# Two graph convolutions: root products moved beside the segment sums, and a dense stage with the middle features on the partitions

**Profile.** The page is one execution under the profiler, slowest core; times in us unless marked ns, Lnnn a source line. Parts: engine busy times, 40 slices in busy tenths (PEclk is TensorE's granted clock), DMA queues, the critical chain, the costliest instruction groups (busy, mean ns, idle before and its releaser), DMA issues. The chain is left out here.

```text
span 3527.1 us, 49553 instructions
## 1 busy us (share of the span) xinstructions
PE 2726.8 (77%) x7754; PEld 1487.7 (42%) x7755; DVE 1754.1 (50%) x4727; ACT 528.2 (15%) x1914; POOL 2145.9 (61%) x2210
## 2 busy tenths in 40 slices
PE   2999788787875999980587787799798887569980
PEld 1444333333364666650233333344333333346650
DVE  8678455555453222214455555432555555543338
ACT  1444100000030222220000000011000000102220
POOL 3777577777676777775577777400677777214430
PEclk9999755666566999995566657699556657559995
DMA  2100133334412111112434443300333334321113
GB/s 66 39 2 2 58 127 125 128 125 138 107 44 75 34 33 34 33 27 75 153 116 129 128 128 116 80 16 18 104 104 105 104 104 129 61 102 63 62 56 108
DMA packets 136908, 287.68 MB, mean 82 GB/s; under 512 B 48929, under 2 KB 79243, under 8 KB 133398
## 3 DMA queue, kind: packets, MB, share of 16 engines
q0 software_dynamic: 95072, 205.14, 20.8%
q1 hardware_dynamic: 35062, 75.17, 5.9%
q10 hardware_dynamic: 6720, 6.77, 0.6%
HBM read 248.34 MB, written 38.58 MB: 81 GB/s over the span
## 5 line engine op out<-in xcount | busy, mean ns | idle before, releaser
L663 PE MATMUL bank<-seg_table_G,seg_table_hot 128*128 128x258 f32 x2640 | 1370.3, 634 | 473.8 <-DMA seg_table_G<-table,seg_table_idx 363.4
L573 POOL DMA_INDIRECT seg_table_G<-table,seg_table_idx x1320 | 1252.8, 949 | 697.3 <-issue 329.9
L663 PEld LDWEIGHTS bank<-seg_table_G,seg_table_hot 128*128 128x128 f32 x2640 | 614.7, 282 | 1229.2 <-DVE wbuf L612 627.9
L605 DVE TENSOR_SCALAR seg_table_hot<-iota_row,seg_table_wl 128x128 f32<-128x128 f32 x1320 | 486.7, 369 | 498.6 <-PE bank L663 347.2
L612 DVE TENSOR_TENSOR wbuf<-wbuf,bank 128x258 f32 x1320 | 559.3, 424 | 280.5 <-PE bank L663 271.1
L193 POOL DMA_INDIRECT records<-rec,pos_dst x416 | 405.5, 975 | 126.8 <-issue 126.8
L999 PE MATMUL bank<-wbuf,ff_hT 128*128 x1408 | 326.4, 381 | 8.0 <-ACT ff_hT L1032 3.5
L343 PE MATMUL bank<-wbuf 128*128 128x440 f32 x768 | 292.8, 543 | 48.9 <-ACT wbuf L317 48.9
L981 PE MATMUL bank<-wbuf,ff_xT 128*128 x704 | 327.9, 601 | 2.4 <-DVE ff_xT L1045 1.5
L193 POOL DMA_INDIRECT records<-wbuf x224 | 254.6, 1137 | 115.5 <-issue 69.2
L648 ACT COPY seg_table_idx<-seg_table_recs 128x4 int32 (+1 forms) x330 | 64.9, 197 | 1591.3 <-DMA seg_table_G<-table,seg_table_idx 1526.8
(11 more groups left out here) (216 smaller groups left out, 1745.9 us busy)
## 6 DMA issues: line engine op xcount, KB each, us to landing
seg_table_G<-table,seg_table_idx POOLq DMA_INDIRECT x1320, 2.7
wbuf<-in_m_w SPq DMA_DIRECT2D x8, 2048.0 KB, 8.7
wbuf<-in_m_w SPq DMA_DIRECT2D x16, 1024.0 KB, 13.8
slots_y<-ff_y SPq DMA_DIRECT2D x56, 128.0 KB, 1.7
records<-rec,pos_dst POOLq DMA_INDIRECT x416, 2.1
table<-wbuf SPq DMA_DIRECT2D x2, 3200.0 KB, 10.9
tokens_x<-wbuf ACTq DMA_DIRECT2D x10, 640.0 KB, 3.3
cb_Y<-tokens_y SPq DMA_DIRECT2D x5, 1280.0 KB, 6.0
```

Source lines behind the costliest of these rows:

```text
L573: pool.indirect_dma_start(G[:, b, 0:D], None, table[:, :], bass.IndirectOffsetOnAxis(idx[:, b // 4, b % 4:b % 4 + 1], 0))\
L605: dve.tensor_scalar(hot[:, b, :], iota_row[:, 0:P], wl[:, b, 1:2], wl[:, b, 0:1], ALU.is_equal, ALU.mult).then_inc(s_hot, 1)
L663: pe.matmul(banks[b][:, 0:AW], hot[:, b, :], G[:, b, :], start=True, stop=True)\
```

**Old kernel.**

- median of 3 runs: 3526.7 us (3526.18 to 3531.13)
- profiled execution: 3528.89 us, span 3527.1 us
- TensorE (PE) busy: 2726.8 us (77%)
- GpSimd (POOL) busy: 2145.9 us (61%)
- VectorE (DVE) busy: 1754.1 us (50%)
- ScalarE (ACT) busy: 528.2 us (15%)
- mean granted TensorE clock: 0.743

**Computes.**

```python
def sage_conv(x, edge_index, Wl, bl, Wr):
    src, dst = (edge_index[0], edge_index[1])
    msg = x[src]
    agg = jax.ops.segment_sum(msg, dst, num_segments=N_NODES)
    cnt = jax.ops.segment_sum(jnp.ones((edge_index.shape[1],), x.dtype), dst, num_segments=N_NODES)
    agg = agg / jnp.maximum(cnt, 1.0)[:, None]
    return agg @ Wl.T + bl + x @ Wr.T
h = sage_conv(x, edge_index, W1l, b1l, W1r)     # 256 -> 512; x here is the layernorm of the residual
h = jax.nn.relu(h)
out = sage_conv(h, edge_index, W2l, b2l, W2r)   # 512 -> 256
x = x + out
```

**Change tried.** Each node tile's product with W1r (two transposes and eight matmuls of 128 columns) is computed in the second segment sum, and its product with W2r (four matmuls of 256 columns) in the third: `turns` calls the two halves of a side job in between the turns of 8 edge tiles, in program order on VectorE, ScalarE and TensorE. The segment sum's products then use 4 banks, the side job the others. The dense stage keeps the middle features on the partitions: W1l is the stationary operand for 4 node tiles at once, the W1r product is added from SBUF, and the hidden tile needs no transpose. Only 4 experts of the last layer are loaded in the second segment sum, and 8 in the routing phase after the third.

```diff
-        def segment_sum(which, table, extra_sp):
+        def segment_sum(which, table, extra_sp, counted, side=None):
+
+            WIDE = AW if counted else D
+            RES = 8 if side is None else 4
...
+                aside = side(ctx, sem) if side is not None else None
+
+                def turns(eng, turn, beside=None):
+                    turn(0)
+                    if beside is None:
+                        with eng.Fori(1, ET // UN) as t:
+                            turn(t)
+                        return
+                    turn(1)
+                    beside[0](0)
+                    turn(2)
+                    beside[1](0)
+                    with eng.Fori(1, NB) as r:
+                        turn(r * 2 + 1)
+                        beside[0](r)
+                        turn(r * 2 + 2)
+                        beside[1](r)
+                    with eng.Fori(2 * NB + 1, ET // UN) as t:
+                        turn(t)
+
...
-                        dve.tensor_scalar(hot[:, b, :], iota_row[:, 0:P], wl[:, b, 1:2], wl[:, b, 0:1],
-                                          ALU.is_equal, ALU.mult).then_inc(s_hot, 1)
+                        if which == 0:
+                            dve.tensor_scalar(hot[:, b, :], iota_row[:, 0:P], wl[:, b, 1:2], wl[:, b, 0:1],
+                                              ALU.is_equal, ALU.mult).then_inc(s_hot, 1)
+                        else:
+                            dve.tensor_scalar(hot[:, b, :], iota_row[:, 0:P], wl[:, b, 1:2], None,
+                                              ALU.is_equal).then_inc(s_hot, 1)
...
-                        a = acc[:, ds(blk * AW, AW)]
-                        dve.tensor_tensor(a, a, banks[b][:, 0:AW], ALU.add).then_inc(s_acc, 1)
+                        a = acc[:, ds(blk * AW, WIDE)]
+                        dve.tensor_tensor(a, a, banks[b % RES][:, 0:WIDE], ALU.add).then_inc(s_acc, 1)
...
+                    turns(dve, lambda t: turn(t, isinstance(t, int) and t == 0), aside and aside[0](dve))
...
+                    turns(act, turn, aside and aside[1](act))
...
-                            at_least(pe, s_acc, (t - 1) * UN + (b + 1))
-                            pe.matmul(banks[b][:, 0:AW], hot[:, b, :], G[:, b, :], start=True, stop=True)\
+                            at_least(pe, s_acc, t * UN + (b + 1 - RES))
+                            pe.matmul(banks[b % RES][:, 0:WIDE], hot[:, b, :], G[:, b, 0:WIDE], start=True, stop=True)\
                                 .then_inc(s_seg, 1)
...
+                    turns(pe, turn, aside and aside[2](pe))
...
-        SAGE_AT = (HEAD[1] - 2) * MOE[1]["PER"]
+        MID_AT = KEEP * MOE[1]["PER"]
...
         def load_phase7(sp, sem, s_seg):
-            for to, w in ((W1[:, 0:2, :], g_w1l), (W1[:, 2:4, :], g_w1r), (W2, g_w2)):
+            for to, w in ((W1[:, 2:4, :], g_w1r), (W1[:, 0:2, :], g_w1l), (W2, g_w2)):
                 sp.dma_start(to, w).then_inc(s_sage, 16)
             experts_early(sp, sem, s_seg)
             sp.wait_ge(s_sage, 48)
...
+        def root_side(ctx, sem):
+            x_in = sb(ctx, "root_x", [P, D])
+            xT = sb(ctx, "root_xT", [P, 2 * P])
+            s_in, s_tp, s_tc, s_mm, s_out = (sem(f"root_{k}") for k in ("in", "tp", "tc", "mm", "out"))
+
+            def on_dve(dve):
+                def row(r):
+                    at_least(dve, s_tp, r)
+                    dve.tensor_scalar(x_in[:, :], rows(resid, r), stats[:, ds(r, 1), 0], stats[:, ds(r, 1), 1],
+                                      ALU.subtract, ALU.mult).then_inc(s_in, 1)
+                return row, lambda r: None
+
+            def on_act(act):
+                def turned(r):
+                    act.wait_ge(s_tp, r + 1)
+                    at_least(act, s_mm, r)
+                    act.copy(xT[:, :], banks[4][:, 0:2 * P]).then_inc(s_tc, 1)
+
+                def result(r):
+                    act.wait_ge(s_mm, r + 1)
+                    act.copy(mid[:, :, ds(r * P, P)], banks[5][:, :].rearrange("p (j n) -> p j n", j=4))\
+                        .then_inc(s_out, 1)
+                return turned, result
+
+            def on_pe(pe):
+                def turn_row(r):
+                    if isinstance(r, int):
+                        pe.wait_ge(s_sage, 48)
+                    pe.wait_ge(s_in, r + 1)
+                    at_least(pe, s_tc, r)
+                    for k in range(2):
+                        mm = pe.transpose(banks[4][:, k * P:(k + 1) * P], x_in[:, k * P:(k + 1) * P], ident[:, :])
+                    mm.then_inc(s_tp, 1)
+
+                def root(r):
+                    pe.wait_ge(s_tc, r + 1)
+                    at_least(pe, s_out, r)
+                    for j in range(4):
+                        for k in range(2):
+                            mm = pe.matmul(banks[5][:, j * P:(j + 1) * P], W1[:, 2 + k, j * P:(j + 1) * P],
+                                           xT[:, k * P:(k + 1) * P], start=(k == 0), stop=(k == 1))
+                    mm.then_inc(s_mm, 1)
+                return turn_row, root
+
+            return on_dve, on_act, on_pe
+
+        segment_sum(1, tab[1], load_phase7, True, root_side)
...
+            FOUR = 4
+            parts = [range(a, min(a + FOUR, NB)) for a in range(0, NB, FOUR)]
...
                 def turn_rows(t):
-                    pe.wait_ge(s_in, t * 2 + 2)
-                    at_least(pe, s_tc, t)
+                    pe.wait_ge(s_in, t + 1)
+                    at_least(pe, s_tc, t - 1)
+                    for q in range(2):
+                        mm = pe.transpose(banks[t % 2][:, q * P:(q + 1) * P], mx[:, t % 2, q * P:(q + 1) * P],
+                                          ident[:, :])
+                    mm.then_inc(s_tp, 1)
+
+                def first_layer(g, j):
+                    n = len(parts[g]) * P
+                    if j == 0:
+                        pe.wait_ge(s_tc, parts[g][-1] + 1)
+                    at_least(pe, s_sum, (g - 1) * 4 + j + 1)
+                    for q in range(2):
+                        mm = pe.matmul(banks[2 + j][:, 0:n], W1[:, q, j * P:(j + 1) * P], mxT[:, g % 2, q, 0:n],
+                                       start=(q == 0), stop=(q == 1))
+                    mm.then_inc(s_m1, 1)
+
+                def second_layer(g, t):
+                    pe.wait_ge(s_ht, g * 4 + 4)
+                    at_least(pe, s_z, t - 1)
                     for q in range(4):
-                        mm = pe.transpose(banks[0][:, q * P:(q + 1) * P],
-                                          mx[:, q // 2, (q % 2) * P:(q % 2 + 1) * P], ident[:, :])
-                    mm.then_inc(s_tp, 1)
-
-                def first_layer(t):
-                    pe.wait_ge(s_tc, t + 1)
-                    at_least(pe, s_h, t)
-                    for q in range(4):
-                        mm = pe.matmul(banks[1][:, :], mxT[:, q, :], W1[:, q, :], start=(q == 0), stop=(q == 3))
-                    mm.then_inc(s_m1, 1)
-
-                def turn_hidden(t):
-                    pe.wait_ge(s_h, t + 1)
-                    at_least(pe, s_ht, t)
-                    for q in range(4):
-                        mm = pe.transpose(banks[2][:, q * P:(q + 1) * P], h[:, q * P:(q + 1) * P], ident[:, :])
-                    mm.then_inc(s_th, 1)
-
-                def second_layer(t):
-                    pe.wait_ge(s_ht, t + 1)
-                    at_least(pe, s_z, t * 2)
-                    for q in range(4):
-                        mm = pe.matmul(banks[3][:, :], hT[:, q, :], W2[:, q, :], start=(q == 0), stop=(q == 3))
+                        mm = pe.matmul(banks[6 + t % 2][:, 0:D], mid[:, q, t * P:(t + 1) * P], W2[:, q, 0:D],
+                                       start=(q == 0), stop=(q == 3))
                     mm.then_inc(s_m2, 1)
 
-
-                turn_rows(0)
-                first_layer(0)
-                turn_rows(1)
-                turn_hidden(0)
-                with pe.Fori(1, NB - 1) as t:
-                    first_layer(t)
-                    turn_rows(t + 1)
-                    second_layer(t - 1)
-                    turn_hidden(t)
-                first_layer(NB - 1)
-                second_layer(NB - 2)
-                turn_hidden(NB - 1)
-                second_layer(NB - 1)
+                for t in parts[0]:
+                    turn_rows(t)
+                for g in range(len(parts)):
+                    ahead = list(parts[g + 1]) if g + 1 < len(parts) else []
+                    for j in range(4):
+                        first_layer(g, j)
+                        if ahead:
+                            turn_rows(ahead.pop(0))
+                    if g > 0:
+                        for t in parts[g - 1]:
+                            second_layer(g - 1, t)
+                for t in parts[-1]:
+                    second_layer(len(parts) - 1, t)
...
                 def copy_rows(t):
+                    g, b = divmod(t, FOUR)
...
```

(167 more changed lines are left out.)

**Outcome.** New time over old: 1.0528, so slower.

The changed kernel takes 3713.16 us (median of 4 runs, 3710.66 to 3719.48) against 3527.15 us (median of 4 runs): 5.3% slower, ratio 1.0528 with a 95% interval of 1.0510 to 1.0546. The profiled execution's span grew from 3527.1 to 3708.9 us, by 181.8 us. The starts of the first and the last gather of each segment sum cut both spans into stages. Each row gives the number of gathers, their shortest, median and longest duration in ns, and the first and last start in us; an indented row gives GpSimd's idle time in us and the number of waits that this releaser ended.

The account below looks back on a forecast made before the run. TensorE was taken to bound the dense stage and GpSimd's gathers to pace the segment sum. 3527 - 95 (dense stage) + 237 (stops) + 13 (third sum) + 5 (expert loading) = 3687 us, range 3605 to 3755.

Parts of the forecast that it names:

- The dense stage saves 95 us, on the critical path: Dense stage: loses half of both layers' passes and six of eight transposes, falling from about 192 to 97 us, nothing overlapping it.
- ScalarE, waiting in order, lets GpSimd run dry twice in two turns: Second sum: ScalarE waits for transposes, then root product, behind the turn's matmuls; late indices stop GpSimd twice per two turns.
- Stops of 4 and 5.5 us, 237 us in all: Second sum: GpSimd's stops estimated at 4 and 5.5 us, 9.5 us a pair, over 25 pairs 237 us added.
- The third sum hides its side work, 13 us: Third sum: ScalarE never waits for its own turn's matmuls and the ring hides VectorE's wait; 13 us added.
- Loading 8 experts in the routing phase costs 5 us: Routing phase after the third sum: loading 8 experts there adds 5 us.
- The other side, 3442 us if ScalarE's waits end before GpSimd has used up its indices: Both sums: side work would be hidden, 3527 - 95 + 10, about 3442 us; a faster kernel was given 0.07.

**Why the time rose by 186 us, and where the prediction was off.**

The main cause: in the second segment sum ScalarE waits, in program order, for side work that TensorE does only after the products of the current turn (8 edge tiles), and so issues the next turn's gather indices too late. GpSimd, which paces the sum at one gather in 1.25 us, runs out of indices and stops 50 times, for 4.85 and 7.05 us in turn, 282 us beyond the usual gaps. The dense stage gave back only 105 us of that. With nothing changed but the place of ScalarE's two side copies, one turn later, the kernel took 3425.5 us instead of 3713.2. With the wait alone, no side work at all, put into the kernel before, it took 3746.0 instead of 3528.1 us.

- *The dense stage saves 95 us, on the critical path.* Right in kind, 10 us too small: the stretch from the second sum's last gather to the third's first fell from 223.4 to 118.5 us, 104.9 us. The forecast put the stage at 192 us before, from a steady tile of 7.7 us, and at 97 after. TensorE was busy 204.3 us in that stretch, 7.3 of them for the last products of the sum, so it was 197; after the change 103.2 less 7.2, or 96. Most of the other 3.9 us lies at the stage's first VectorE instruction, which had waited 4.36 us, last for the bias load, and now waits 0.88. The pieces named for the saving don't give 95 us either: half of the two layers' 182.0 us is 91, and six of eight transposes are 23 us more by their groups (15.5 and 15.1 us before). The groups of the stage did fall by 108.4 us (212.6 to 104.2), but TensorE's busy time by 101, since the groups' times overlap.
- *ScalarE, waiting in order, lets GpSimd run dry twice in two turns.* Right, and it is what decides the sign. In the changed kernel's trace an index copy starts at 2200.59 us that needs only the first four gathers of the turn before it (the fourth starts at 2190.64 and lands some 2.7 us later, by the median); it came behind a side copy that ScalarE had waited 13.60 us for. The Trainium skill's page "PSUM — Partial Sum Buffer", section "Engine vs sequencer instructions", says that the queues of ScalarE, VectorE and GpSimd are strict FIFO; the trace agrees. One reading under this step was off: in the kernel before, index copies are not what GpSimd waits for within the sum (3 waits, 39.9 us, 38.7 of them ahead of the first gather). In the changed kernel they are (51 waits, 336.1 us).
- *Stops of 4 and 5.5 us, 237 us in all.* This is the term that was mis-sized: beyond the usual gap they are 4.55 and 6.75 us, 282 us. By its pieces (landing, two passes, transposes or 16 passes, copies) the forecast's 9.5 us a pair is the idle time from one gather's end to the next one's start, and that was 11.9 us. One piece was left out: GpSimd's next gather starts 0.84 us after the index copy ends (2200.79 to 2201.63; 0.84 or 0.85 at each of the 50 stops). One was too small: the two side copies took 0.37 and 0.58 us where 0.2 was put for every copy. Together that is 2.2 of the missing 2.4 us. The usual gap of 0.30 us wasn't taken off, which brought the forecast 15 us nearer by luck. The 16 passes, at 2.5 us or more, were priced about right: 25 bursts took 61.8 us, 2.47 each, from 1.95 to 3.55.
- *The third sum hides its side work, 13 us.* Right in kind, and it cost less, 5.6 us: there ScalarE only waits for the product of the pair before. What is left shows as 13 waits of 0.4 to 1.6 us between GpSimd's gathers, 6 us beyond the usual gap, the longest of them ended by TensorE's products; which part of the side work brings them wasn't tried.
- *Loading 8 experts in the routing phase costs 5 us.* It cost nothing: the time from the third sum's last gather to the end, which holds that phase, changed by -0.9 us.
- *The other side, 3442 us if ScalarE's waits end before GpSimd has used up its indices.* This didn't happen in the change as made, but the kernel with the two copies one turn later is that case, and took 3425.5 us. So the side work itself was never the loss: TensorE had room, and computing every root product twice in that kernel still left 3425.2 us.

The errors were of opposite sign (dense stage 10 us, third sum 7 and loading 6 too dear; stops 45 us too cheap), so they cancelled in part, by luck: 160 us was forecast and 186 measured (182 between the two profiled spans).

**What to carry to other kernels.**

When work is added beside a paced loop, look first at the engine that feeds the pace-setter, not at the engine with the most work. An in-order wait there can cost the latency of the whole chain, however idle the engine is: here 4.4 us a turn, for a wait with no work behind it. Put the added instruction behind the next iteration's feeding instructions, so that its wait overlaps with theirs; here that took the kernel from 3713.2 to 3425.5 us. A pace-setter without slack didn't catch up its stops (282.5 us of them, in a sum that grew by 282.3), so count stops times length before counting work.

**What the runs showed of the hardware.**

I had not expected that the paced sum's own products would be faster beside side work. The windows over whole sums (length, PE, PEld, DVE, ACT and POOL busy, granted clock, DMA share, GB/s), second and third sum before the change:

```profile
1703.00:2255.00 552.00, 431.02 (x868) 202.59 (x868) 301.82 (x874) 40.83 (x216) 417.07 (x440) 0.64 0.42 125
...
2478.00:3029.00 551.00, 462.94 (x869) 200.51 (x870) 302.86 (x875) 40.83 (x216) 417.18 (x440) 0.61 0.38 108
```

With the side work, and ScalarE's two side copies one turn later, so that GpSimd doesn't stop:

```profile
1703.00:2255.00 552.00, 415.51 (x1320) 246.60 (x1320) 297.49 (x900) 63.12 (x269) 417.18 (x440) 0.78 0.40 114
...
2372.00:2929.00 557.00, 379.85 (x1069) 215.20 (x1070) 303.06 (x924) 57.15 (x243) 416.95 (x440) 0.84 0.37 103
```

The granted clock, a mean over time at 1.2 and at 2.4 GHz, rose from 0.64 to 0.78 and from 0.61 to 0.84. The second sum's own 880 passes went from 618 to 516 ns on average, and TensorE was busy for less time with 1320 records than with 868 (415.5 against 431.0 us). With every root product computed twice the clock of that sum was 0.81; in the changed kernel, where the same side work is spread over 834 us with 50 stops, it was 0.62. The Trainium skill's page "TensorE: Matmul & The Clock Gate", section "What's actually happening", says that a monitor sets the clock by how busy the array has lately been; these means agree, with more work in the same time at a higher clock, but no run here separates the work from its place in the turn. The time of the sums didn't follow (550.6 us with the side work, 551.3 us before), since GpSimd paces them.
